# Statistics that stay in SBUF, fewer scalings, and an early load, in a kernel of four chained layers

### What does this kernel compute?

```python
def _gn(v, G=16, eps=1e-5):            # group normalization: 2 channels to a group
    g = v.reshape(B_, G, C_ // G, H_, W_)
    return ((g - mean(g)) / sqrt(var(g) + eps)).reshape(v.shape)

x = x + conv3x3(_gn(x), sign(weight)) / DIV          # layer 0
x = x + irfft2(weights1 * rfft2(_gn(x))[:16, :16])   # layer 1, lowest modes only
x = x + depthwise3x3(_gn(x), predicted kernels)      # layer 2
x = x + row_lstm(_gn(x))                             # layer 3: 256 steps, one column each
# row_lstm: gates of column t = W2 x(skewed) + b2 + W1[:, :, 0] h(t-1, row above) + W1[:, :, 1] h(t-1) + b1
```

### What does the change do?

- The statistics of convolution 2 go by two small transfers per image from `grp_o` straight to an SBUF tensor `stats3` of 128 partitions (once for each half); the recurrence uses it in place of `st`, and its four loads go.
- The 16 scalings of the recurrence's input weights become 4, one for each group of 32 partitions; `wxb` is laid out in the order of the gates of `wx`.
- Of the recurrence's 6 warming matmuls ahead of `wx`, 1 stays; behind the mean matmuls stand 4 of 512 columns in place of one of 256.
- For image 1 of the transform, rows 16 to 127 of the first two quarters are loaded by convolution 1, at the tenth of the 16 steps of its last image, into a buffer `near`; the transform loads rows 0 to 15 of them and the other halves (`far`).
- The transform's constants, statistics and weights are issued from ScalarE's queue in place of SyncE's, and VectorE makes the third shifted copy of the weights ahead of the first modes, not behind them.

```diff
+LATE_ROWS = 16
...
+def load_near(eng, src, n, near, nb, p0, p1, loaded):
+    rows = src[n, C // 4 * nb:C // 4 * (nb + 1), p0:p1].rearrange("c p w -> p c w")
+    eng.dma_start(near[p0:p1, nb % 2], rows).then_inc(loaded, 16)
+
+def load_far(eng, src, n, far, nb, loaded):
+    rows = src[n, C // 4 * nb:C // 4 * (nb + 1), P:2 * P].rearrange("c p w -> p c w")
+    eng.dma_start(far[:, nb % 2], rows).then_inc(loaded, 16)
...
+                    if not second and n and h == NCH + 1:
+                        for k in range(4):
+                            sp.wait_ge(stored[k], n * 16 * (4 * S + (k == 3)) + 2 * 16 * S + 1)
+                        for nb in range(2):
+                            load_near(sp, dst, 1, near, nb, LATE_ROWS, P, near_loaded)
                 sp.wait_ge(grp_ready, n + 2)
-                sp.dma_start(image(stats, n).rearrange("b c s -> (b c) s"), grp_o[0:C, :]).then_inc(grp_stored, 16)
+                if second:
+                    for half in range(2):
+                        first = C * (NB * half + n)
+                        sp.dma_start(stats[first:first + C, :], grp_o[0:C, :]).then_inc(grp_stored, 16)
+                else:
+                    sp.dma_start(image(stats, n).rearrange("b c s -> (b c) s"), grp_o[0:C, :]).then_inc(grp_stored, 16)
...
         @block.sync
         def _(sp):
-            sp.dma_start(fh[:], const["fh"].rearrange("p (a b) -> p a b", a=2)).then_inc(setup, 16)
-            sp.dma_start(fw[:], const["fw"].rearrange("p (a b c) -> p a b c", a=2, b=2)).then_inc(setup, 16)
-            sp.dma_start(ident[:], const["ident"]).then_inc(setup, 16)
-            sp.dma_start(st[:], stats.rearrange("b c s -> c b s")).then_inc(setup, 16)
-            flat = weights.rearrange("i o x y r -> i (o x y r)")
-            sp.dma_start(wm[group(0), shifted(0)], flat).then_inc(w_loaded, 16)
+            for nb in range(2):
+                load_near(sp, src, 1, near, nb, 0, LATE_ROWS, near_loaded)
             for nb in range(4):
                 if nb >= 2:
                     sp.wait_ge(col_ready, 4 + nb - 1)
-                for f in range(2):
-                    load_plain(sp, src, 1, xh[nb % 2], nb, f, loaded[nb % 2])
+                    load_near(sp, src, 1, near, nb, 0, P, loaded[nb % 2])
+                load_far(sp, src, 1, far, nb, loaded[nb % 2])
...
+            act.dma_start(fh[:], const["fh"].rearrange("p (a b) -> p a b", a=2)).then_inc(setup, 16)
+            act.dma_start(fw[:], const["fw"].rearrange("p (a b c) -> p a b c", a=2, b=2)).then_inc(setup, 16)
+            act.dma_start(ident[:], const["ident"]).then_inc(setup, 16)
+            act.dma_start(st[:], stats.rearrange("b c s -> c b s")).then_inc(setup, 16)
+            flat = weights.rearrange("i o x y r -> i (o x y r)")
+            act.dma_start(wm[group(0), shifted(0)], flat).then_inc(w_loaded, 16)
...
                     shift_weights(1)
+                    shift_weights(3)
...
-                if n == 0:
-                    shift_weights(3)
...
-            for half in range(2):
-                for g in range(NB):
-                    sp.dma_start(st[group(half, g)], stats[g]).then_inc(setup, 16)
             load(sp, 0, 0, PART, 0, CW, first_loaded)
...
             pe.wait_ge(cleared, 1)
-            for _ in range(6):
-                warm(WARM)
+            warm(WARM)
             pe.wait_ge(wx_ready, 1)
...
             ins.then_inc(mean_through, 1)
-            warm(WARM // 2)
+            for _ in range(4):
+                warm(WARM)
             pe.wait_ge(ready, 1)
...
-                    for k, pair in enumerate(GATES):
-                        for a, q in enumerate(pair):
-                            ins = v.tensor_scalar(wx[half][here, k, a, g], wxb[here, q], scl[here, 0:1], None, ALU.mult)
+                    ins = v.tensor_scalar(wx[half][here, :, :, g], wxb[here].rearrange("p (k a) o -> p k a o", k=2), scl[here, 0:1], None, ALU.mult)
```

More of the change, by code:

```diff
@@ L73, in image, with conv_phase @@
     return t[n:n + 1]
-def conv_phase(nc, layer, src, dst, stats, xa0, xa0_loaded, plain_loaded, tt, eh, ew, const, par):
+def conv_phase(nc, layer, src, dst, stats, xa0, xa0_loaded, plain_loaded, near, near_loaded, tt, eh, ew, const, par):
     second = layer == 2
@@ L234, in store @@
                               oc[o][3 * C:P, HB - 1:HB, :]).then_inc(stored[o], 16)
+        N_GRP = 32 if second else 16
         block = ctx.enter_context(nc.Block(name=f"conv{layer}"))
@@ L242, in _ @@
                 sp.sem_inc(stored[o], 1)
-            sp.sem_inc(grp_stored, 16)
+            sp.sem_inc(grp_stored, N_GRP)
             if second:
@@ L273, in _ @@
                 sp.wait_ge(stored[o], NB * 16 * (4 * S + (o == 3)) + 1)
-            sp.wait_ge(grp_stored, (NB + 1) * 16)
+            sp.wait_ge(grp_stored, (NB + 1) * N_GRP)
         @block.gpsimd
@@ L621, in output_norm @@
                 dve.wait_ge(ostat, n * HC + 4)
-                dve.wait_ge(grp_stored, n * 16)
+                dve.wait_ge(grp_stored, n * N_GRP)
                 dve.sem_inc(passed, 1)
@@ L693, with modes_phase @@
 NQ = MM // QUAD
-def modes_phase(nc, src, stats, weights, const, xa0, xa0_loaded, plain_loaded, tt, eh, ew, par, wx, wxb, wh, bias):
+def modes_phase(nc, src, stats, weights, const, xa0, xa0_loaded, plain_loaded, near, near_loaded, tt, eh, ew, par, wx, wxb, wh, bias):
     with ExitStack() as ctx:
@@ L711, in modes_phase @@
         W_PAD = 2 * (QUAD - 1)
-        xh = [sb(f"xh{u}", [P, 2, CH, W]) for u in range(2)]
+        far = sb("far", [P, 2, CH, W])
         wm = sb("wm", [P, W_PAD + W_ALL])
@@ L726, in modes_phase @@
         plain = plain_rows(xa0)
-        ordered = xh[0][0:M].rearrange("p f c w -> p (f c w)").rearrange("p (k r b y c) -> p k r b y c", r=2, b=NB, k=QUAD, y=M // QUAD)
+        ordered = near[0:M].rearrange("p f c w -> p (f c w)").rearrange("p (k r b y c) -> p k r b y c", r=2, b=NB, k=QUAD, y=M // QUAD)
         cps = ctx.enter_context(nc.psum_tensor("cps_md", [P, 4, 512], F32))
@@ L808, in columns @@
                         pe.wait_ge(plain_loaded, 16 * 2 * (nb + 1))
-                        rows = plain[:, :, CH * nb:CH * (nb + 1)]
+                        rows = [plain[:, f, CH * nb:CH * (nb + 1)] for f in range(2)]
                     else:
-                        pe.wait_ge(loaded[nb % 2], 32 * (nb // 2 + 1))
-                        rows = xh[nb % 2]
+                        if nb < 2:
+                            pe.wait_ge(near_loaded, 16 * 4)
+                        pe.wait_ge(loaded[nb % 2], 16 if nb < 2 else 48)
+                        rows = [near[:, nb % 2], far[:, nb % 2]]
                     for q in range(4):
                         for half in range(2):
-                            ins = nc.tensor.matmul(cps[group(q), nb], fh[:, half], rows[:, half, q:q + 5:4, :],
+                            ins = nc.tensor.matmul(cps[group(q), nb], fh[:, half], rows[half][:, q:q + 5:4, :],
                                                    start=half == 0, stop=half == 1)
@@ L951, in lstm_weights @@
                     for q in range(4):
-                        v.tensor_scalar(wxb[C * g:C * (g + 1), q], turned_w[0][:, q], by_gate(q, 1.0), None, ALU.mult)
+                        v.tensor_scalar(wxb[C * g:C * (g + 1), (*GATES[0], *GATES[1]).index(q)], turned_w[0][:, q], by_gate(q, 1.0), None, ALU.mult)
                 for g in range(NB):
@@ L1014, with lstm_phase @@
 GATES = ((1, 2), (0, 3))
-def lstm_phase(nc, src, out, stats, wx, wxb, wh, bias):
+def lstm_phase(nc, src, out, st, wx, wxb, wh, bias):
     with ExitStack() as ctx:
@@ L1038, in lstm_phase @@
         cell, ig = (sb(n, [NB * C, H]) for n in ("cell", "ig"))
-        st = sb("st", [P, 2])
         ones = sb("ones", [P, HALF, PAD])
@@ L1045, in lstm_phase @@
         spare = vals[:, 1, 1]
-        setup = sem("setup")
         link = sem("link")
@@ L1114, in lstm_phase @@
         cells = img[:, 0:HALF * WX].rearrange("p (r w) -> p r w", w=WX)
-        N_SETUP = 16 * 2 * NB
         N_STORES = 16 * 2 * NB
@@ L1291, in _ @@
             nc.scalar.activation(root[:], veps[:], ACT.Sqrt).then_inc(root_ready, 1)
-            act.wait_ge(setup, N_SETUP)
             act.wait_ge(cleared, 1)
@@ L1341, in fc @@
                 return vals[LOW, c, 0, THIRD:THIRD + r1 - r0]
-            dve.wait_ge(setup, N_SETUP)
             chained(v.tensor_scalar(veps[:], st[:, 1:2], EPS, None, ALU.add))
@@ L1478, in program @@
     stats1 = nc.dram_tensor("stats1", (NB, C, 2), F32).ap()
-    stats3 = nc.dram_tensor("stats3", (NB, C, 2), F32).ap()
     lstm = {"W2": x["L3_conv_W2"], "W1": x["L3_conv_W1"], "b1": x["L3_conv_b1"], "b2": x["L3_conv_b2"]}
@@ L1485, in program @@
         bias = whole.enter_context(nc.sbuf_tensor("bias", [P, 2], F32))
+        stats3 = whole.enter_context(nc.sbuf_tensor("stats3", [P, 2], F32))
         with ExitStack() as convs:
@@ L1492, in program @@
             plain_loaded = convs.enter_context(nc.semaphore("plain_loaded"))
```

(8 more changed lines are left out.)

### What did one profiled run look like?

How to read it: one execution, slowest core, us unless ns; L and a number is a source line. 1 busy time by engine, 2 the same in 40 slices (tenths; PEclk the granted TensorE clock), 3 DMA queues, 4 the chain that set the end, 5 groups by cost and what they waited for, 6 DMA issues and landing times.

```text
span 1341.5 us, 18414 instructions; the slowest of 8 cores (1333.7 to 1341.5 us)
## 1 busy us (share of the span) xinstructions
PE 1142.5 (85%) x6230; PEld 708.9 (53%) x6230; DVE 732.8 (55%) x2682; ACT 569.0 (42%) x1800; POOL 442.1 (33%) x412
## 2 busy tenths in 40 slices
PE   0299999463679999998899989999999999999992
PEld 0133333133563444333465557888888877766661
DVE  4355322355572636222244446677777777777872
ACT  0022222131725151222233335666676666766661
POOL 0111120000451101110074755545554444444442
PEclk9999999755677999999799999999999999999996
DMA  9999799695975444785499603040210401203004
GB/s 197 221 284 248 180 306 310 156 284 107 203 139 139 116 111 113 173 205 142 66 200 200 99 11 54 1 64 1 40 24 2 64 1 19 45 1 51 14 1 63
DMA packets 267215, 156.20 MB, mean 116 GB/s; under 512 B 158928, under 2 KB 258832, under 8 KB 267088
## 3 DMA queue, kind: packets, MB, share of 16 engines
q1 hardware_dynamic: 210096, 85.66, 33.0%
q10 hardware_dynamic: 46656, 35.27, 10.2%
q0 software_dynamic: 10368, 34.09, 9.7%
HBM read 70.30 MB, written 50.33 MB: 90 GB/s over the span
## 4 chain that ended last, share of the span: by engine, by line
PE 31%; SPq 6%; DVE 5%; ACT 4%; POOL 2%; DMA 1%; issue 1%; DVEq 0%; POOLq 0%
PE sums_ls L1240 14%; PE sums_ls L1193 10%; PE vals_ls L1158 7%; SPq L1125 6%; DVE hid_ls L1386 2%; ACT vals_ls L1299 2%; DMA img_ls<-x 1%; POOL chunk_ls L1449 1%; DVE vals_ls L1366 1%; DVE ig_ls L1371 1%; ACT vals_ls L1307 1%; DVE cell_ls L1376 1%; POOL chunk_ls L1446 1%; POOL chunk_ls L1470 0%; ACT hid_ls L1312 0%
## 5 line engine op out<-in xcount | busy, mean ns | idle before, releaser
L360 PE MATMUL cps_l<-xb_l,wf_l 128*64 128x512 f32 x744 | 336.4, 607 | 0.0
L1240 PEld LDWEIGHTS sums_ls<-hid_ls,wh 128*128 128x128 f32 x1760 | 232.9, 190 | 142.6 <-DVE hid_ls L1386 71.4
L1240 PE MATMUL sums_ls<-hid_ls,wh 128*128 128x60 f32 (+27 forms) x1760 | 286.1, 285 | 24.3 <-DVE hid_ls L1386 10.6
L1158 PE MATMUL vals_ls<-ones_ls,wh 128*128 128x288 f32 (+10 forms) x786 | 252.4, 420 | 4.3 <-POOL ones_ls L1430 4.3
L1446 POOL TENSOR_SCALAR chunk_ls<-hid_ls 64x512 f32<-64x512 f32 (+15 forms) x98 | 136.0, 1387 | 326.2 <-DVE hid_ls L1386 171.6
L1193 PE MATMUL sums_ls<-img_ls,wx 128*128 128x184 f32 (+21 forms) x1100 | 232.8, 328 | 4.6 <-ACT vals_ls L1299 4.6
L508 ACT ACTIVATE oc_l<-cps_l,nb_l 128x512 f32<-128x512 f32 x128 | 88.1, 690 | 305.6 <-PE cps_l L360 247.5
L1299 ACT ACTIVATE vals_ls<-sums_ls,bias 128x60 f32<-128x60 f32 (+27 forms) x440 | 132.8, 302 | 162.9 <-PE sums_ls L1240 158.5
L1386 DVE SCALAR_TENSOR_TENSOR hid_ls<-gate_ls,vals_ls 64x85 f32<-64x85 f32 (+27 forms) x696 | 156.2, 224 | 81.0 <-ACT vals_ls L1307 76.3
L358 PE MATMUL cps_l<-xa,wf_l 128*64 128x512 f32 x384 | 180.8, 620 | 9.1 <-issue 8.7
L685 DVE BATCH_NORM_STATS2 ost_l<-oc_l 128x6 f32<-128x512 f32 x128 | 82.2, 684 | 176.7 <-ACT oc_l L508 176.1
(11 more groups left out here) (160 smaller groups left out, 928.4 us busy)
## 6 DMA issues: line engine op xcount, KB each, us to landing
x<-oc_l ACTq DMA_DIRECT2D x252, 128.0 KB, 2.7
xb_l<-xa POOLq DMA_DIRECT2D x64, 258.0 KB, 4.1
xb_l<-xa_l POOLq DMA_DIRECT2D x64, 258.0 KB, 3.9
out_dram<-chunk_ls SPq DMA_DIRECT2D x30, 512.0 KB, 9.4
img_ls<-x SPq DMA_DIRECT2D x16, 896.0 KB, 18.6
xa<-in_x_dram SPq DMA_DIRECT2D x32, 256.0 KB, 11.2
xa_l<-in_x_dram SPq DMA_DIRECT2D x32, 256.0 KB, 11.7
xa<-x SPq DMA_DIRECT2D x8, 1024.0 KB, 26.1
```

What stands on the lines that cost most here:

```text
L360: ins = nc.tensor.matmul(cps[2 * C:P, b], wf[u][:, dw], copy_b[:, :, dw:dw + W], **f)
L1158: nc.tensor.matmul(spare[:, 0:n], tile(wh, 1), ones[:].rearrange("p r w -> p (r w)")[:, 0:n], start=True, stop=True)
L1240: nc.tensor.matmul(to[k], tile(wh, k), hid[:, (t - 1) % RING, r0:r1], start=False, stop=True, skip_group_check=True).then_inc(sums_ready[k ...
```

### How long did it take before?

| what | us |
|---|---|
| median of 3 runs (1337.25 to 1377.09) | 1337.8 |
| the profiled execution's own time | 1343.27 |
| span of its slowest core | 1341.5 |
| convolution 1, to 242 us: TensorE busy / DMA share | 178.44 / 0.96 |
| transform, 242 to 335 us: TensorE busy | 47.6 |
| convolution 2, 335 to 638 us: TensorE busy / DMA share | 273.27 / 0.65 |
| recurrence begins, 638 to 662 us: TensorE busy / granted clock | 17.95 / 0.67 |
| recurrence, 662 to 800 us: GpSimd busy / DMA share | 83.75 / 0.77 |
| recurrence, 800 to 1341.5 us: TensorE busy / GpSimd busy | 498.50 / 258.69 |

### What was expected?

The prediction took joints where each stage waits for the one ahead as the limit: 7.5 us from the transform plus 1.7 us from the recurrence, 1337.8 - 9.2 = 1328.6 us, range 1320 to 1335.

### Faster or slower?

Change in run time: -0.41%.

The kernel after took 1334.1 us (1331.2 to 1335.7, 10 runs), the kernel before 1339.8 us in runs beside it: a ratio of 0.9959, 95% interval [0.9948, 0.9969], so 5.5 us (4.2 to 7.0) or 0.4% faster. I had forecast 9.2 us. In some executions the cores of one die run slower, at a lower granted clock; no ratio here uses them.

A forecast was written before the change was run, and what follows sets the result against it.

The forecast's parts named there:

- 7.5 us on the transform: Transform: earlier image quarters 6.6 us, earlier weight shift some 2 us, less 1 us for constants beside image loads.
- 1.7 us on the recurrence: Start of the recurrence: about 8 us of latency goes, but only 0.4 + 1.3 us was counted as kept.
- that frees the buffers of the last quarter 6.6 us earlier, and its wait, which ended at 293.0 us, should move with it: Transform, image 1: first two quarters end at 273.2 us instead of 279.8, so the last quarter's wait ends 6.6 us earlier.
- 3.67 us for each quarter: Transform, image 1: both first quarters there by 266 us, ending at 265.8 + 2 x 3.67 = 273.2 us.
- I had taken off 1 us for that: Transform: 1 us lost because the constants now land beside image loads.
- the weight shift behind the first modes: Transform: VectorE's last weight shift ended after the last quarter's matmuls; put ahead of the first modes, it saves some 2 us.
- most is given back at step 48: Recurrence: GpSimd waits 17.3 us for the image and VectorE 0.4 us for GpSimd, so 1.7 us stays, not 8.
- counted 1.3 us: Recurrence: the image load starts only about 1.3 us earlier, as four statistics loads go and one more small store comes.
- What comes back: Start of the recurrence: some of the 8 us saved comes back in the four warming matmuls behind the means; no size given.

### Why was the prediction wrong, though the time fell in its range?

**What sets the measured outcome.** The kernel became 5.5 us faster, and the joint between convolution 2 and the recurrence is the cause: with the statistics kept in SBUF, 4 scalings and the new warming, and nothing else changed, the kernel took 0.9949 [0.9935, 0.9964] of the time before, 6.8 us less. With only the transform's part changed it took 0.9989 [0.9970, 1.0008], 1.5 us less. I had put 7.5 us on the transform and 1.7 us on the recurrence. The total missed by 3.7 us of 9.2 and the parts were the wrong way round: that the time fell in the range was luck, as two errors of opposite sign partly cancelled. (The two parts' 6.8 and 1.5 us sum to 8.3; the intervals are too wide to say that they don't add up to 5.5.)

**The step that failed first: in the transform, "that frees the buffers of the last quarter 6.6 us earlier, and its wait, which ended at 293.0 us, should move with it".** The transform works on image 1 in four quarters, and the third and fourth can be loaded only when the first and second are done. The first two quarters do finish 4.8 us earlier in the mean (276.8 against 281.6 us), but the fourth quarter's start moved by 1.9 us only (294.9 to 293.0). In each of the eight kernels profiled, 19 to 20.5 us lie in the mean of the cores between the issue of the third quarter's load and the start on the fourth (16.6 to 23.8 us on single cores); two quarters are 4 MB, and in the mean they take that time whether the second is issued 2.2 or 5.9 us behind the first. What counts is the third quarter's issue, and that hangs on the end of the first quarter, which moved by 2.0 us (275.8 to 273.8). Its start hardly moved (272.2 to 271.9 us); nearly all of the 2.0 us is that its matmuls took 1.9 us in place of 3.6, at a granted clock of 1.00 in place of about 0.5; TensorE had idled ahead of them before (4.32 us on the slowest core) and no longer did. I had taken 3.67 us for each quarter in both kernels. The early load removed the first quarter's wait for its image, but the constants and the statistics now share the DMA engines with 2.25 MB of image: the transfer of the statistics took 12.4 us from issue to landing on the slowest core after, 7.4 us on that of before (10.6 and 5.5 us in the mean of the cores). I had taken off 1 us for that; it was 5.1 us (6.6 to 11.7 us from the block's start). With the constants put ahead of the image again the wait for the statistics fell to 5.6 us and the wait for the image came back with 6.6 us. The early load also seems to hold up the end of convolution 1: the transform's block began at 248.7 to 251.5 us in the mean of the cores in the four kernels with it, at 247.5 to 248.9 us in the four without, one execution of each. The Trainium skill says, in "DMA: Bandwidth & Descriptors", section "Queues, rings and completion order", that each DMA engine serves the queue rows it has work for in turn, packet by packet. By that rule small transfers on ScalarE's queue would be slowed by large ones on SyncE's, and the traces agree (12.4 against 7.4 us).

**The step that held:** the weight shift behind the first modes delayed VectorE's copies. I forecast some 2 us; from the fourth quarter's start to the second row modes it took 10.3 us before and 7.0 after, so 3.3 us. With the recurrence's part and that one move alone the kernel took 0.9936 [0.9922, 0.9950], no worse than with the whole change. And with that move and the recurrence's part kept, the new queues and the new order of the loads without the early load gave 0.9992 [0.9983, 1.0002]: queues and order lost some 7.5 us, and the early load only made up for them.

**Why even the mean core's gain in the transform is not the kernel's.** The mean core reached the second row modes 5.3 us earlier, the last one 2.8 us (307.8 to 305.0), and with the transform's part alone the last was at 309.3. The time is that of the last core. I summed one core's rows and took the sum for all. In the kernel after, the cores start on the fourth quarter 12.9 to 20.1 us after the issue of its load, and this difference goes by pairs of neighbouring cores (0 and 1, 2 and 3, and so on). Whichever of a pair issued its third quarter's load first had 16.6 to 18.7 us from there to the fourth quarter's start, the other 19.4 to 21.8. In three other kernels with the new queues and order (the transform's part alone, constants ahead, no early load) it was the same in every pair: 17.4 to 19.7 against 20.3 to 23.1 us; with one short warming matmul in three pairs of four, and in the three kernels with the old loads in nine pairs of twelve. Why the second of a pair waits longer no run isolates.

**The step on the recurrence: "most is given back at step 48".** The forecast let the recurrence keep only 1.7 of some 8 us, since VectorE at step 48 would wait for GpSimd to read a hidden row, and GpSimd for the image. That read a wait wrongly. These are the rows it leaned on, in the kernel before, slowest core (timelines of GpSimd, ScalarE and VectorE):

```profile
745.85 0.77 POOL L1446 TENSOR_SCALAR chunk_ls<-hid_ls 64x164 f32<-64x164 f32 x1 [17.29 <-DMA img_ls<-x]
746.70 3.37 POOL L1449 TENSOR_SCALAR chunk_ls<-hid_ls 64x348 f32<-64x348 f32 x2
...
751.54 0.75 POOL L1446 TENSOR_SCALAR chunk_ls<-hid_ls 64x164 f32<-64x164 f32 x1
752.37 3.39 POOL L1449 TENSOR_SCALAR chunk_ls<-hid_ls 64x348 f32<-64x348 f32 x2
...
758.99 0.28 ACT L1299 ACTIVATE vals_ls<-sums_ls,bias 128x57 f32<-128x57 f32 x1 [1.11 <-PE sums_ls L1240]
...
769.50 0.43 DVE L1386 SCALAR_TENSOR_TENSOR hid_ls<-gate_ls,vals_ls 64x57 f32<-64x57 f32 x2 [0.35 <-POOL chunk_ls L1446]
```

The pieces that step 48 needs were done at 746.70 + 3.37 = 750.1 us, and step 48's gates began on ScalarE only at 759.0: about 9 us of room, not none. The wait of 0.4 us stands at 769.5, at step 52, whose pieces were done at 752.37 + 3.39 = 755.8 us. VectorE waits there for GpSimd's count and for ScalarE's tanh; the idle time was put down to GpSimd, which had long been done. Besides, the image load itself took 5 us less from the block's start to GpSimd's next batch (104.3 to 99.3 us in the mean), where I had counted 1.3 us.

**How the joint is worth 6.8 us on the last core and less on the others.** From the last matmul of convolution 2 to step 16 the cores needed 51.9 to 58.2 us, mean 54.8, with statistics through HBM (16 cores of two kernels), and 50.1 to 51.0 us, mean 50.3, with statistics in SBUF (40 cores of five kernels). The mean gains 4.5 us, the latest core 7.2 us. Three things add up. The block waits for the store: 8.5 to 12.8 us after the last matmul through HBM, 8.1 to 8.6 us into SBUF. VectorE no longer waits for the load: block to bias 8.9 to 12.3 us, then 3.84 us always (1.6 us of this is the 12 scalings saved; no run separates them from the statistics). And on the cores whose bias came 11.8 us or more after the block (5 of 16) TensorE ran out of warming matmuls and steps 0 to 15 took 35.1 to 35.6 us in place of 32.5; in the kernel before, the mean granted clock of the slowest core was 0.52 from 654 to 661 us, so nearly all at the lower level (1.2 GHz), although it had been 1.00 from 648 to 654 us, when TensorE was busy for 3.76 of 6 us (busy times by stretch):

```profile
648.00:654.00 6.00, 3.76 (x17) 2.08 (x16) 3.87 (x24) 2.53 (x3) 0.00 (x0) 1.00 0.65 91
654.00:661.00 7.00, 7.00 (x21) 4.91 (x20) 1.62 (x10) 1.39 (x6) 0.00 (x0) 0.52 0.43 69
```

What comes back is 4.8 us between bias and the first step, behind the warming matmuls, as I forecast in kind; but taking them away brought nothing that can be told (0.9950 [0.9934, 0.9967] against 0.9959 [0.9948, 0.9969]), for the first 16 steps then took 2.5 us longer, and over the block's first 20 us the granted clock was 0.65 in place of 0.82.

### What carries over to other kernels?

A few hundred bytes that one stage hands the next were better kept in SBUF: the gain was less the mean latency than the cores on which it was long, and in a kernel timed by its last core those are what counts. When a load is moved ahead, follow the next transfer behind it in the chain: here the wait moved to the statistics and to the last 4 MB, and the kernel with one reordered VectorE copy and all loads as before was no slower than the one with the early load. Whether a wait named in a list is one, or hides slack, shows only when the time at which its releaser was done is compared with the time of the waiter.

### What did the runs show of the hardware that I had not expected?

- A store of 32 rows of 8 bytes to HBM, behind 128 KB stores of the same core, let the next block begin 8.5 to 12.8 us after the last matmul, differently on each core; two such stores into SBUF, 8.1 to 8.6 us. From issue to landing the store took 2.5 to 7.0 us in the kernel before, the stores into SBUF 1.7 us on every core. The Trainium skill says, in "DMA: Bandwidth & Descriptors", section "Latency and other measured facts", that a transfer's fixed cost is mostly the receipt from the target memory and shrinks as the load on HBM does. The direction agrees; what part of the 12.8 us is that receipt no run here shows.
- The same load pattern on eight cores at once did not take the same time on each: from the issue of the fourth quarter's load to its use, 12.3 to 15.0 us before, 12.9 to 20.1 us after, when the two last quarters' loads were issued 3 us apart in place of 6.
- Sixteen scalings of 32 x 32 took 2.75 us (172 ns each), four of 32 x 128 took 1.16 us (290 ns each): the same elements, 1.6 us less.
